# Rearranging the prologue of a macaron block: clears while loading, rectifiers and table edges on ScalarE, zero products in other places

## The edit

It has five parts. GpSimd clears `v_pad` and `v_far` first, `qh[1]` after the first normalisation, and `qe`/`qo` and the ones in `v_pad`/`v_far` after the second; VectorE clears `qh[0]` and `qq[0]` before it waits for x. The first transposes wait for the constants alone, not for the first layer's weights. All four rectifiers of a half are ScalarE's, and so are the four copies that fill the edges of the relative key table `tr`; GpSimd halves `b2`. The twelve zero products before the first layer go. The later ones become 7 and 3 before the second transposes (from 4 and 2), 10 new ones before the stacking, 8 within it (from 2), 3 new ones behind the value projection, and 4 new ones between the last `compact` and the last `project`.

```diff
-WARM_START, WARM_NORM, WARM_STACK = 12, (4, 2), 2
+WARM_NORM, WARM_SPLIT, WARM_STACK, WARM_VALUES, WARM_END = (7, 3), 10, 8, 3, 4
@@ sync: the constants' load has a semaphore of its own
+        cst_loads = [(cst_sb[:, 0:C_SPREAD], cst[:, 0:C_SPREAD])]
+        up_loads = [(w1_sb[:], w1), (b1_sb[:], b1)]
@@ tensor
-            warm(WARM_START, ps_s[:, 0:S])
-            pe.wait_ge(up_loaded, 16 * len(up_loads))
+            pe.wait_ge(cst_loaded, 16)
             for hf in range(2):
                 transpose_half(0, hf)
+            pe.wait_ge(up_loaded, 16 * len(up_loads))
...
-                pe.wait_ge(relu_act, hf + 1)
-                pe.wait_ge(relu_dve, hf + 1)
+                pe.wait_ge(relu_done, hf + 1)
...
             pe.wait_ge(x1_made, 2)
+            warm(WARM_SPLIT, ps_x[:, 3 * 512:4 * 512])
             pe.wait_ge(q_spread[0], 4 * PARTS)
...
             mm.then_inc(v_done, 1)
+            warm(WARM_VALUES, ps_s[:, 2 * S:3 * S])
...
             compact(3)
+            warm(WARM_END, ps_r)
             project(3)
@@ scalar
             for hf in range(2):
-                act.wait_ge(up_done, 2 * hf + 1)
-                for i in range(2):
+                for i in range(NC):
+                    act.wait_ge(up_done, 2 * hf + i // 2 + 1)
                     ins = act.activation(hT[:, i, ...], ps_s[...], ACT.Relu, bias=b1_sb[:, i:i + 1])
-                ins.then_inc(relu_act, 1)
+                ins.then_inc(relu_done, 1)
             act.wait_ge(stk_loaded, 16)
             act.copy(stk_bf[:].rearrange("p n r -> p (n r)"), stk_f).then_inc(stk_cast, 1)
+            act.wait_ge(tr_step, 8)
+            for n in range(2):
+                rows, a, z = slice(HALF * n, HALF * n + HALF), TR0 - REL + n, TR0 + REL + n
+                act.copy(tr[rows, 0:a], tr[rows, a:a + 1].to_broadcast([HALF, a])).then_inc(tr_step, 1)
+                act.copy(tr[rows, z + 1:TRW], tr[rows, z:z + 1].to_broadcast([HALF, TRW - z - 1])).then_inc(tr_step, 1)
@@ vector
             dve.memset(zeros[:], 0.0).then_inc(zeros_set, 1)
+            dve.memset(qh[:, 0].rearrange("p h q -> p (h q)").bitcast(F32), 0.0).then_inc(zeroed, 1)
+            dve.memset(qq[:, 0].rearrange("p h q -> p (h q)").bitcast(F32), 0.0).then_inc(zeroed, 1)
             dve.wait_ge(x_loaded, 16)
             moments(0, x_in, range(NC))
             normalise(0, x_in, range(NC))
-            dve.wait_ge(up_loaded, 16 * len(up_loads))
+            dve.wait_ge(cst_loaded, 16)
...
-            dve.wait_ge(down_loaded, 16 * len(down_loads))
-            dve.tensor_scalar(b2_half[:], b2_sb[:], 0.5, None, ALU.mult).then_inc(half_made, 1)
-            relu_half(0)
-            relu_half(1)
-            dve.wait_ge(tr_step, 8)
-            for n in range(2):
-                ... (the four edge copies, as dve.tensor_copy)
             first_residual(0)
@@ gpsimd
             pool.memset(minus_half[:], -0.5).then_inc(halves_set, 1)
-            pool.memset(qh[:, 0]...) ; pool.memset(qh[:, 1]...) ; pool.memset(qq[:, 0]...)
+            pool.memset(v_pad[:], 0.0).then_inc(ones_set, 1)
+            pool.memset(v_far[:], 0.0).then_inc(ones_set, 1)
             pool.wait_ge(halves_set, 1)
             root(1, 0, NC)
-            pool.memset(v_pad[:], 0.0).then_inc(ones_set, 1)
-            pool.memset(v_far[:], 0.0).then_inc(ones_set, 1)
+            pool.wait_ge(xn_made, NC)
+            pool.memset(qh[:, 1].rearrange("p h q -> p (h q)").bitcast(F32), 0.0).then_inc(zeroed, 1)
+            pool.wait_ge(down_loaded, 16 * len(down_loads))
+            pool.tensor_scalar(b2_half[:], b2_sb[:], 0.5, None, ALU.mult).then_inc(half_made, 1)
+            pool.wait_ge(half_made, 1)
+            pool.wait_ge(x_loaded, 16)
+            pool.tensor_tensor(xb, x_in, b2_half[:]..., ALU.add).then_inc(xb_made, 1)
+            for hf in range(2):
+                root(2 + hf, 2 * hf, 2 * hf + 2)
+            pool.wait_ge(xn_made, 2 * NC)
             pool.wait_ge(ones_set, 2)
             ... (the eight small memsets of ones)
-            (half_made, xb and the two roots stood here)
             for dst in (qe, qo):
                 pool.memset(dst.rearrange("p i s -> p (i s)").bitcast(F32), 0.0).then_inc(qeo_zeroed, 1)
```

More of the change, by code:

```diff
@@ L228, in post @@
             return ps_x[:, 1536 + P * i:1536 + P * (i + 1)]
-        x_loaded, up_loaded, down_loaded = sem("x_loaded"), sem("up_loaded"), sem("down_loaded")
+        x_loaded, cst_loaded, up_loaded, down_loaded = sem("x_loaded"), sem("cst_loaded"), sem("up_loaded"), sem("down_loaded")
         qkv_loaded, stk_loaded, relk_loaded = sem("qkv_loaded"), sem("stk_loaded"), sem("relk_loaded")
@@ L238, in build @@
         transposed, xnT_made = sem("transposed"), sem("xnT_made")
-        up_done, relu_act, relu_dve, down_done = sem("up_done"), sem("relu_act"), sem("relu_dve"), sem("down_done")
+        up_done, relu_done, down_done = sem("up_done"), sem("relu_done"), sem("down_done")
         half_made, xb_made, x1_made, x1_biased = sem("half_made"), sem("xb_made"), sem("x1_made"), sem("x1_biased")
@@ L270, in build @@
         out_t = out.rearrange("(t p) d -> t p d", p=P)
-        up_loads = [(cst_sb[:, 0:C_SPREAD], cst[:, 0:C_SPREAD]), (w1_sb[:], w1), (b1_sb[:], b1)]
+        cst_loads = [(cst_sb[:, 0:C_SPREAD], cst[:, 0:C_SPREAD])]
+        up_loads = [(w1_sb[:], w1), (b1_sb[:], b1)]
         relk_loads = [(relk_f, relk_rows)]
@@ L338, in _ @@
             sp.dma_start(x_in, x_t).then_inc(x_loaded, 16)
-            for loads, loaded in ((up_loads, up_loaded), (relk_loads, relk_loaded), (down_loads, down_loaded),
+            for loads, loaded in ((cst_loads, cst_loaded), (up_loads, up_loaded), (relk_loads, relk_loaded), (down_loads, down_loaded),
                                   ([(stk_f, stk)], stk_loaded), (qkv_loads, qkv_loaded), (late_loads, late_loaded)):
@@ L955, in lower_part @@
                 lower_count[0] += 1
[L957 to L963, removed]
             def mask(G, parities):
@@ L1232, in _ @@
             pool.memset(minus_half[:], -0.5).then_inc(halves_set, 1)
-            pool.memset(qh[:, 0].rearrange("p h q -> p (h q)").bitcast(F32), 0.0).then_inc(zeroed, 1)
-            pool.memset(qh[:, 1].rearrange("p h q -> p (h q)").bitcast(F32), 0.0).then_inc(zeroed, 1)
-            pool.memset(qq[:, 0].rearrange("p h q -> p (h q)").bitcast(F32), 0.0).then_inc(zeroed, 1)
+            pool.memset(v_pad[:], 0.0).then_inc(ones_set, 1)
+            pool.memset(v_far[:], 0.0).then_inc(ones_set, 1)
             pool.wait_ge(halves_set, 1)
             root(1, 0, NC)
-            pool.memset(v_pad[:], 0.0).then_inc(ones_set, 1)
-            pool.memset(v_far[:], 0.0).then_inc(ones_set, 1)
+            pool.wait_ge(xn_made, NC)
[4 more added lines that the diff above has]
+            pool.wait_ge(x_loaded, 16)
+            pool.tensor_tensor(xb, x_in, b2_half[:].unsqueeze(1).to_broadcast([P, NC, D]),
+                               ALU.add).then_inc(xb_made, 1)
+            for hf in range(2):
+                root(2 + hf, 2 * hf, 2 * hf + 2)
+            pool.wait_ge(xn_made, 2 * NC)
             pool.wait_ge(ones_set, 2)
@@ L1247, in _ @@
             ins.then_inc(seats_set, 1)
[L1248 to L1253, removed]
             for dst in (qe, qo):
```

## The computation

```
x = x + 0.5 * ffn(layernorm(x))       # 128 -> 512, relu, -> 128
x = x + attention(layernorm(x))       # 16 heads of 8, relative keys and values, |distance| clipped at 128
x = x + 0.5 * ffn(layernorm(x))       # the same FFN weights

content  = einsum('bhqd,bhkd->bhqk', q, k)
relative = einsum('bhqd,qkd->bhqk', q, rel_k[idx])
w   = softmax((content + relative) / sqrt(8))
out = einsum('bhqk,bhkd->bhqd', w, v) + einsum('bhqk,qkd->bhqd', w, rel_v[idx])
```

## The kernel as it stood

| | |
|---|---|
| time, median of 2 runs | 154.36 us |
| the profiled execution's own time | 152.68 us |
| its span, slowest core (core 7) | 150.9 us |
| span of the 8 cores | 148.3 to 150.9 us |
| busy PE / DVE / ACT / POOL | 130.3 / 123.1 / 91.1 / 22.8 us |
| mean granted clock, core 7 | 0.955 |

### Its profile

One profiled execution on the slowest core, in us unless ns is written; L12 is line 12 of the kernel. 1 busy time (PEld: TensorE's weight loads), 2 busy tenths in 40 slices (PEclk: granted clock), 3 DMA queues, 4 the chain that ended last, 5 costly groups with the idle time before them and its releaser, 6 DMA issues.

```text
span 150.9 us, 6474 instructions; the slowest of 8 cores (148.3 to 150.9 us)
## 1 busy us (share of the span) xinstructions
PE 130.3 (86%) x2952; PEld 110.3 (73%) x2952; DVE 123.1 (82%) x209; ACT 91.1 (60%) x119; POOL 22.8 (15%) x40
## 2 busy tenths in 40 slices
PE   6719996385399999999899999999999999998673
PEld 2107883274288999998798899889998987897463
DVE  0498387998975899999976999999999999953731
ACT  3004313579258779999793876976979467860140
POOL 7390215541000000000000000030000034000220
PEclk9985799959969999999999999999999999999999
DMA  7674066089364027003700000000000000000001
GB/s 96 170 221 136 2 147 270 2 253 278 99 124 89 4 47 160 12 4 75 138 4 4 4 4 4 7 4 4 4 17 4 4 4 4 0 22 4 4 0 35
DMA packets 17146, 9.32 MB, mean 62 GB/s; under 512 B 10840, under 2 KB 16608, under 8 KB 16992
## 3 DMA queue, kind: packets, MB, share of 16 engines
q1 hardware_dynamic: 17120, 8.92, 23.8%
HBM read 6.29 MB, written 2.64 MB: 59 GB/s over the span
## 4 chain that ended last, share of the span: by engine, by line
PE 62%; DVE 23%; issue 6%; DMA 3%; POOL 2%; ACT 2%; DVEq 0%; POOLq 0%
PE ps_s L423 12%; PE ps_s L416 10%; PE ps_x L486 6%; PE ps_x L465 5%; PE ps_x L445 5%; PE ps_x L437 4%; PE ps_s L551 4%; DVE k L947 4%; DVE weights L916 3%; PE ps_s L428 3%; DMA weights<-x 3%; PE ps_s L465 2%; PE ps_x L538 2%; PE ps_x L513 2%; PE ps_x L500 2%
## 5 line engine op out<-in xcount | busy, mean ns | idle before, releaser
L1011 DVE TENSOR_TENSOR weights<-weights,mb 128x2048 f32<-128x2048 f32 (+1 forms) x17 | 36.8, 2171 | 0.0
L734 ACT COPY weights<-ps_s 128x1024 f32<-128x1024 f32 x32 | 32.0, 1021 | 6.2 <-PE ps_s L423 4.9
L742 ACT ACTIVATE weights<-weights 128x2048 f32<-128x2048 f32 (+1 forms) x17 | 30.7, 1817 | 2.3 <-DVE weights L1011 2.2
L416 PE MATMUL ps_s<-qh,k 128*128 128x64 bf16 x512 | 26.5, 196 | 0.9 <-issue 0.7
L423 PE MATMUL ps_s<-qq,tr 128*128 128x32 bf16 x640 | 26.2, 194 | 0.0
L416 PEld LDWEIGHTS ps_s<-qh,k 128*128 128x128 bf16 x512 | 21.7, 100 | 4.3 <-issue 1.3
L423 PEld LDWEIGHTS ps_s<-qq,tr 128*128 128x128 bf16 x640 | 22.5, 100 | 0.0
L986 DVE TENSOR_TENSOR mtmp<-weights 128x1024 f32<-128x1024 f32 x15 | 18.2, 1217 | 1.8 <-ACT weights L734 1.7
L1273 POOL TENSOR_TENSOR rstd<-var,minus_half 128x1 f32<-128x1 f32 x4 | 2.2, 555 | 100.0 <-DVE var L1035 100.0
L748 ACT COPY mb<-ps_x 128x512 f32<-128x512 f32 x16 | 9.4, 590 | 9.8 <-PE ps_x L445 9.7
L1001 DVE TENSOR_REDUCE top<-ps_x 128x4 f32<-128x512 f32 x16 | 10.9, 681 | 2.3 <-PE ps_x L437 2.1
(11 more groups left out here) (134 smaller groups left out, 197.9 us busy)
## 6 DMA issues: line engine op xcount, KB each, us to landing
stack_q<-weights SPq DMA_DIRECT2D x6, 288.0 KB, 3.4
tv<-relv_ext SPq DMA_DIRECT2D x1, 1536.0 KB, 7.5
qq<-stack_q SPq DMA_DIRECT2D x6, 256.0 KB, 5.2
qh<-stack_q SPq DMA_DIRECT2D x6, 128.0 KB, 4.2
stack_q<-weights SPq DMA_DIRECT2D x3, 192.0 KB, 4.2
w_sb<-w SPq DMA_DIRECT2D x2, 256.0 KB, 4.8
weights<-stk SPq DMA_DIRECT2D x1, 512.0 KB, 7.7
cst_sb<-cst SPq DMA_DIRECT2D x1, 352.0 KB, 3.8
```

What stands on the lines that cost most here:

```text
L416: pe.matmul(bank[:, 2 * UQ * a:2 * UQ * (a + 1)], k2[:, a, P * c:P * c + P], qh[:, g % 2, 2 * a:2 * a + 2, UQ * j:UQ * j + UQ], start=(a = ...
L734: act.copy(dst, src).then_inc(evacuated, 1)
L742: act.activation(v, v, ACT.Exp, scale=SCALE).then_inc(exped, 1)
L1011: dve.tensor_tensor(v, v, m, ALU.subtract).then_inc(shifted, 1)
```

## On the chip

New time over old: 0.968, so faster.

The changed kernel takes 149.01 us (median of 11 runs, 147.96 to 150.48) against 154.36 us (median of 10, 152.84 to 155.59): a ratio of 0.968, 95% interval 0.963 to 0.973, so it is 3.2% faster. The profiled execution took 149.15 us with a span of 147.4 us.

The account below looks back on a forecast made before the run. Engine-to-engine handoffs bound the first 41 us, then PE is busy nearly all the time, so prologue savings reach the end almost whole. 2.7 + 0.3 + 0.2 + 0.7 - 0.4 = 3.5 us gives 150.9 us, between 149.2 and 153.0.

Parts of the forecast that it names:

- over 2% faster as the likeliest: Whole kernel: chances 0.55 faster by over 2%, 0.40 within 2%, 0.05 slower.
- the main mechanism: First normalisation: VectorE and GpSimd's clears hinder each other on SBUF; clearing while x loads takes 2.7 us off the chain.
- The clears beside the first normalisation cost 2.7 us: First normalisation, from 7.24 us: four VectorE instructions fall from 4.12 to about 1.4 us once v_pad and v_far clear earlier.
- The second normalisation's gain, less what the moved clears cost the splitting copies, is +0.3 us: Second normalisation, 1.47 us beside the qe and qo clears: moving them behind it slows splitting copies; net 0.3 us saved.
- The table's edges on ScalarE give 0.2 us: Before the first residual at 20.44 us: edges, ending at 20.40, fill idle ScalarE time; 0.2 us saved.
- The products ahead of the first layer bought little, and removing them costs nothing: Before the first layer: zero products end at 6.5 us, yet the layer runs largely at the lower clock; removal costs nothing.
- The later products give 0.7 us, less 0.4 where they outlast their gaps, those at the end included: PE's gaps: keeping up the clock, 0.79 in 42 to 48 us, saves 0.7 us; longer runs outlasting gaps cost 0.4 us.
- The products at the end: Zero products before the last projection: counted within the 0.4 us cost of longer runs that outlast their gaps.
- The transposes then wait for the constants alone: First transposes, after the shortened first normalisation: only the constants hold them up; no separate size given.
- The sum: Whole kernel: 2.7 + 0.3 + 0.2 + 0.7 - 0.4 = 3.5 us saved, so 150.9 us.

## Review

### Why the prediction was right on the whole, and where it was not

The forecast was 150.9 us, between 149.2 and 153.0, and over 2% faster as the likeliest; the median is 149.01 us, 0.2 us below that range (the ratio of 0.968 to the kernel before puts it at 149.4, just inside). The direction and the main mechanism were right, and the gain was half as large again as forecast. The main cause of the measured gain is that VectorE's first normalisation no longer stands still behind GpSimd's two large clears: its four instructions take 1.12 us instead of 4.12. With the early clears alone put back in their old order, the attention scores, which follow the prologue, start at 40.2 us again instead of 37.2 (means of 8 cores), and the kernel takes 151.87 us, within 1% of the kernel before. The second cause is the zero products in later places: alone on the kernel before they bring 1.0% (0.7 to 1.3%), 1.6 us, behind the start of the scores. Together 3.0 + 1.6 = 4.6 us, beside a measured 3.2% (5.0 us, interval 4.2 to 5.8).

- *The clears beside the first normalisation cost 2.7 us.* Right: 3.0 us at the first layer's start with the early clears put back alone (11.6 against 8.5), and 3.0 at the scores. The forecast put the four instructions at 1.4 us undisturbed, and they take 1.12. In the trace before, the first of the four instructions took 3.54 us, through both clears of 1.80 us each. The Trainium skill, "SBUF — State Buffer", "Who interferes with whom", says that a VectorE instruction in one of its two-port modes, which `tensor_scalar` and `copy` can enter, and a GpSimd one exclude each other for the whole instruction; the trace agrees, with 3.54 us beside the clears and 0.35 without them.
- *The second normalisation's gain, less what the moved clears cost the splitting copies, is +0.3 us.* Wrong in sign: this is the first step that failed. From the first residual to the stacking the changed kernel is 0.55 us slower (10.91 us against 10.35, means of 8 cores). The normalisation gained 0.87 us (1.47 to 0.60), but the eight copies behind it, which split k and q for the stacking, went from 2.41 to 3.54 us. They took 1.89 us once the clears lay in VectorE's idle stretch, which brought the stacking 1.4 us closer to the residual. The rows of before showed how a clear blocks; the same price should have been put on the copies.
- *The table's edges on ScalarE give 0.2 us.* The stretch from first layer to residual is 0.2 us shorter, but the edges moved together with the rectifiers and the halving of `b2`, and no run takes them apart.
- *The products ahead of the first layer bought little, and removing them costs nothing.* True of the kernel before, where PE then idled 4.4 us, but carried over to a kernel in which that gap is closed. With the twelve products back and the later ones as before in the changed kernel, the gap is 0.19 us on one core, and its first layer takes 3.69 us, where the changed kernel's takes 5.5 us on the mean of its cores. On the four cores of the die that kept its clock the scores start 1.3 us earlier than in the same kernel without the twelve (36.0 against 37.3 us). But in all six executions of that kernel other cores ran at a mean granted clock of 0.79 to 0.80, and it took 157.1 to 158.2 us. Why they did stays open, and so whether the gain can be had for the whole kernel.
- *The later products give 0.7 us, less 0.4 where they outlast their gaps, those at the end included.* This term was sized too small, at 0.3 us net: on the kernel before they gave 1.6 us, of which the profiled executions show 0.9 us while the scores run and 0.3 us behind them. In the changed kernel they gain elsewhere: with the later products as before there, nothing is lost up to the last score (113.8 us in both) and 1.3 us behind it. The products at the end I had counted as a cost. No cost shows, and they probably pay: without the new products 4 of 8 cores of the changed kernel fell to the lower clock in the last FFN, and one of them needed 8.55 us instead of 6.43 from the last projection to the end. But in the profiled execution of the kernel before, which has none at the end, all cores take 6.43 us, and how the gain divides among the five places was not measured.
- *The transposes then wait for the constants alone.* True and worth nothing: with them waiting for the weights again, every mean up to the scores is within 0.1 us of the changed kernel's.
- The sum. With the first clears 0.3 us larger, the copies 0.85 us worse and the later products 1.3 us better, the forecast's 3.5 us become about 4.2, the low end of the interval: the errors partly cancelled, which is luck. In the profiled executions the two causes are enough. The mean span of the cores fell by 3.7 us, and taking the causes back one at a time costs 2.5 us (clears) and 1.3 us (later products). The median times differ by 5.35 us. The profiled execution of the kernel before took 152.68 us, less than each of its ten timed runs on that chip, and the two profiled executions differ by only 3.5 us. The spread of the cores adds a part: the slowest core lies 2.3 us above the mean of the eight in the 24 executions of the kernel before, on the two chips of the experiments, in which no core fell to 0.84 or below, and 1.7 us in twelve of the changed kernel. Of those cores of before, the ones at a mean clock near 0.91 have spans of 151.8 us and the ones at 0.93 of 149.9; the profiled execution has none below 0.93. That a typical run of before loses more to the granted clock than the profiled one did is likely, but only argued.

### What to carry to other kernels

Look for VectorE instructions whose duration is several times that of their likes, and read what GpSimd does in the same microseconds; put its clears where VectorE waits for a load or for PE, not merely off the path. Moving a clear away from one victim is worth its time only if there is no second one behind it: ask which VectorE work runs beside its new place. A filler of zero products must be judged by what follows its end: closing the idle time behind it can turn a useless one into a useful one on a core, and the whole kernel has to be timed on all cores, as here some of them lost their clock with it (0.80). A few zero products in short gaps before the last stages may pay although every gap there looks harmless.

### What the runs showed of the hardware

- A GpSimd clear holds up VectorE's copies and `tensor_scalar` instructions that run from SBUF to SBUF to its very end: copies ended 0.04 us after the clear and 0.04 us after the addition that followed. A second clear queued behind the first was served before the waiting VectorE instruction: 3.54 us for one `tensor_scalar` beside two clears of 1.80 us. Between the later clears and the addition one waiting copy did get through.
- Not all is held up: VectorE's own clears took 0.91 us each for 1024 elements beside GpSimd's, and ended before them.
- The granted clock in the rows says nothing ahead of its first recorded change. In the changed kernel (core 3) the row says 1.00 from 8 to 15 us, but its first record begins at 14.2 us. Up to there the first layer's instructions, from the second on, start 0.43 us apart, and behind it 0.22 us apart: the lower and the upper level. Where a record exists, the pace follows it: in the kernel before (core 7) it says 0.50 from 10.4 to 17.2 us, and the first layer's instructions speed up at 17.2. Ahead of the first record the durations have to be read. The changed kernel, core 3, and then the kernel before, core 7:

```profile
8.00:15.00 7.00, 6.43 (x17) 5.22 (x18) 3.96 (x8) 2.79 (x7) 2.54 (x3) 1.00 0.72 180
L552 PE MATMUL ps_s<-weights,w_sb x16: 379/634/797, 8.6 to 14.7; 128*128 128x256 f32 x16
```

```profile
10.40:17.20 6.80, 6.26 (x16) 4.75 (x17) 5.04 (x15) 1.59 (x4) 2.02 (x10) 0.50 0.39 95
```

- A clock near 0.81 can hold on two cores of a die while the other two keep 1.00 for most of the span: with the old zero products in the changed kernel, cores 4 and 5 had it from 12.9 and 12.7 us nearly to the end (mean clock 0.80 and 0.79), cores 6 and 7 never (0.95).
- The clock can fall in the last 10 us of a kernel that had kept it for 90 us, on some cores (4 of 8) and not on others. With the later zero products as before, core 2, busy time by stretch:

```profile
60.00:110.00 50.00, 50.00 (x1456) 45.30 (x1455) 48.59 (x51) 40.75 (x44) 1.39 (x2) 1.00 0.11 21
...
135.00:140.00 5.00, 3.32 (x16) 2.52 (x15) 2.93 (x10) 0.46 (x3) 2.00 (x4) 0.75 0.01 3
140.00:150.00 10.00, 4.92 (x24) 4.73 (x24) 1.29 (x4) 1.74 (x7) 0.00 (x0) 0.70 0.05 13
```
